# One sitting of value matmuls for every four heads, and fourteen slots of exponentials

## The diff under test

The boundary of the sittings moves from units 3, 7 and 9 to unit 9 alone: the 16 value matmuls of a group are issued together, in the order of the key tiles 0, 1, 2, 3, after the tenth exponential. The place of that sitting in the plan is that of the third before. `PT` has 14 slots in place of 8, so the exponentials of four more units may be written before the sitting is over. The accumulation in PSUM starts at key tile 0, as before, and is closed at key tile 3.

```diff
-PT_SLOTS = 8
-QUAD_ENDS = (3, 7, 9)
+PT_SLOTS = 14
+QUAD_ENDS = (9,)
 QUADS = len(QUAD_ENDS)
 N_PV = GROUPS * QUADS
...
                         for kt, hh, u, c in sorted(parts):
                             ins = pe.matmul(ps[32 * hh:32 * hh + 32, BANK_O + grp % 2, kt * P:S], lhsT=va[a][:, kt, 4 * grp + hh, :],
-                                            rhs=PT[:, u % PT_SLOTS, c:c + (T - kt) * P], start=quad == 0, stop=quad == QUADS - 1)
+                                            rhs=PT[:, u % PT_SLOTS, c:c + (T - kt) * P], start=kt == 0, stop=kt == T - 1)
```

## The computation

```python
xn = _layernorm(x)
qkv = xn @ w_qkv.T + b_qkv                       # q, k, v: (8, 16, 512, 8)
scores = einsum('bhqd,bhkd->bhqk', q, k) / sqrt(8)
scores = scores + where(k <= q, -(q - k), -1e30)
probs = softmax(scores, axis=-1)
out = einsum('bhqk,bhkd->bhqd', probs, v)        # the sum that the change regroups
x = x + out.reshape(8, 512, 128) @ w_out.T + b_out + ffn(xn)
```

## Baseline

| | |
|---|---|
| time, median of 3 runs (lowest to highest) | 1257.0 us (1254.84 to 1260.45) |
| profiled execution: its time, its span | 1244.2 us, 1242.5 us |
| TensorE busy, weight loads | 1023.4 us (82%), 667.0 us (54%) |
| VectorE busy | 772.8 us (62%) |
| ScalarE busy | 472.0 us (38%) |
| granted TensorE clock, mean | 0.909 |

### Its profile

The page is one execution under the profiler, slowest core; times in us unless marked ns, Lnnn a source line. Parts: engine busy times, 40 slices in busy tenths (PEclk is TensorE's granted clock), DMA queues, the critical chain, the costliest instruction groups (busy, mean ns, idle before and its releaser), DMA issues. The chain is left out here.

```text
span 1242.5 us, 23097 instructions
## 1 busy us (share of the span) xinstructions
PE 1023.4 (82%) x7827; PEld 667.0 (54%) x7882; DVE 772.8 (62%) x2109; ACT 472.0 (38%) x829; POOL 44.5 (4%) x56
## 2 busy tenths in 40 slices
PE   1478897989798999829889898979898777699997
PEld 1224544444444455423556575656566456488886
DVE  6487775777577757167474656646564967565553
ACT  0115563647364745706234342415243211122321
POOL 4100000000000000010000000000000000000000
PEclk8579999999899999959899999989899885799998
DMA  7322303031212210000000000000000000000000
GB/s 178 81 53 42 67 15 70 27 55 40 45 38 45 54 28 3 1 1 3 1 2 1 1 3 1 1 3 2 1 1 4 1 1 1 1 10 17 8 17 17
DMA packets 34943, 29.13 MB, mean 23 GB/s; under 512 B 5248, under 2 KB 33632, under 8 KB 34816
## 3 DMA queue, kind: packets, MB, share of 16 engines
q1 hardware_dynamic: 30400, 23.84, 8.5%
q10 hardware_dynamic: 4416, 3.67, 1.1%
HBM read 18.10 MB, written 8.45 MB: 21 GB/s over the span
## 5 line engine op out<-in xcount | busy, mean ns | idle before, releaser
L654 DVE TENSOR_REDUCE l_mx<-ps 128x1 f32<-128x512 f32 (+3 forms) x352 | 214.3, 639 | 81.9 <-PE ps L492 77.6
L585 ACT ACTIVATE l_PT<-ps 128x512 f32<-128x512 f32 x320 | 181.2, 596 | 94.3 <-PE ps L512 90.8
L488 PE MATMUL ps<-l_kS,l_qS 128*128 128x256 bf16 (+3 forms) x489 | 124.4, 311 | 21.8 <-DVE l_mx L654 12.4
L508 PE MATMUL ps<-l_qS,l_kS 128*128 128x128 bf16 (+3 forms) x480 | 110.9, 300 | 0.4 <-ACT l_PT L585 0.2
L488 PEld LDWEIGHTS ps<-l_kS,l_qS 128*128 128x128 bf16 x512 | 44.4, 99 | 107.6 <-DVE l_mx L654 62.7
L492 PE MATMUL ps<-maskb,identb 128*128 128x128 bf16 (+2 forms) x352 | 88.9, 253 | 7.6 <-DVE l_mx L654 6.6
L512 PE MATMUL ps<-maskb,identb 128*128 128x256 bf16 (+1 forms) x320 | 81.7, 255 | 10.6 <-issue 5.7
L526 PE MATMUL ps<-l_PT,l_va 128*32 128x512 f32 (+3 forms) x1024 | 88.7, 442 | 1.7 <-ACT l_PT L585 1.7
L1164 PEld LDWEIGHTS ps<-l_lv,l_PT 128*128 128x128 f32 x512 | 65.2, 204 | 21.0 <-issue 14.5
L1164 PE MATMUL ps<-l_lv,l_PT 128*128 128x65 f32 x512 | 66.7, 287 | 6.8 <-issue 3.5
L508 PEld LDWEIGHTS ps<-l_qS,l_kS 128*128 128x128 bf16 x512 | 45.0, 100 | 48.8 <-issue 13.5
(11 more groups left out here) (285 smaller groups left out, 1875.7 us busy)
## 6 DMA issues: line engine op xcount, KB each, us to landing
by_feature<-l_part SPq DMA_DIRECT2D x16, 384.0 KB, 2.5
l_qS<-by_feature SPq DMA_DIRECT2D x96, 64.0 KB
l_kS<-by_feature SPq DMA_DIRECT2D x96, 64.0 KB
out_dram<-xs SPq DMA_DIRECT2D x8, 256.0 KB, 2.3
w<-in_L_ffn_W_dram ACTq DMA_DIRECT2D x2, 256.0 KB, 11.4
nat<-in_L_ffn_wkv_heavy_dram SPq DMA_DIRECT2D x1, 512.0 KB, 10.4
xs<-in_L_attn_x_dram SPq DMA_DIRECT2D x1, 512.0 KB, 12.6
wkvl<-in_L_ffn_wkv_light_dram ACTq DMA_DIRECT2D x1, 512.0 KB, 7.7
```

The costliest lines, as they stand in the source:

```text
L488: pe.matmul(ps[:, n % 2, x * N:(x + 1) * N], lhsT=q[:, h, qt * P:(qt + 1) * P], rhs=k[:, h, 0:N], start=x == 0, stop=False)
L508: pe.matmul(ps[:, bank, c:c + N], lhsT=kS[a][:, h, kt * P:(kt + 1) * P], rhs=qS[a][:, h, kt * P:S], start=c == 0, stop=False)
L585: act.activation(PT[:, n % PT_SLOTS, :], ps[:, BANK_S + n % SLOTS, :], ACT.Exp).then_inc(exped, 1)
L654: dve.tensor_reduce(mx[:, grp % 2, qt, heads[0]:heads[-1] + 1], ps[:, n % 2, 0:len(heads) * (qt + 1) * P].rearrange("p (h k) -> p h k", h= ...
```

## Forecast, written ahead of the run

The prediction took TensorE to set the pace in layer 0, with VectorE close behind. From 1257 us it took off 9 us and added 3 us, for 1251 us, between 1239 and 1265.

## Measured

Run time went up by 1.4%.

| | before | changed |
|---|---|---|
| time, median of 6 runs (lowest to highest) | 1255.53 us (1248.21 to 1260.45) | 1276.93 us (1264.79 to 1290.7) |
| ratio | 1 | **1.0141**, interval 1.009 to 1.0192 |
| profiled execution: its time, its span | 1244.2 us, 1242.5 us | 1285.33 us, 1283.6 us |
| TensorE busy (share of its span) | 1023.4 us (82%) | 1040.0 us (81%) |
| VectorE busy | 772.8 us (62%) | 771.5 us (60%) |

The change made the kernel 1.4% slower, some 18 us. The changed kernel's profiled execution is one of its two slowest, which the ratio leaves out (the two medians above, which hold them, stand 1.017 apart), and that of before is a quick one. So the traces are used for the kind of wait and where it lies, and sizes are taken from the ratios.

A forecast was written before the change was run, and what follows sets the result against it.

The forecast's parts named there:

- 9 us won: Layer 0, TensorE: two value sittings removed in each of 32 groups, 64 x 0.14 us of fill and drain saved.
- 3 us given back: Layer 0: part of the work removed where VectorE is nearly full becomes TensorE waiting for it; estimated cost 3 us.
- The length of the sitting: Layer 0, TensorE: a group's 1,280 columns take 2.29 us in one sitting against about 2.57 us in three.
- VectorE's short stock of scores: Two PSUM banks give VectorE about 1.1 us of reductions, so a 2.29 us sitting starves it for 1.2 us or more.
- turns into a wait: The first sitting lay where VectorE is nearly full; part of what is removed there makes TensorE wait for VectorE.
- the strongest other way: VectorE sets each group's first half: removal gains nothing, the long sitting adds some 0.4 us, 14 us in all; slower 0.24.

## Review

### Why the prediction was wrong

The forecast was 1251 us, 0.5% faster, as 9 us won less 3 us given back; the change measured 1.4% slower.

**The main cause is the place, not the length.** Merging the sittings also moved four fifths of a group's value work (1,024 of 1,280 columns, 2.0 us) from its first and middle part to its end. The measurement that shows it keeps the three short sittings and crowds them where the one sitting stands, with one unit of each kind of scores between them. Compared in kernels where a wait for a DMA had been taken out of both, the crowding alone cost 1.5% (1.0089 against 0.9937, give or take 0.5%), 19 us, or 0.6 us a group. In the first half of a group VectorE has the long reductions and the splitting of the maxima, and holds TensorE up: with the sittings gone from there TensorE stands 0.51, 0.23 and 0.42 us before three units of the maxima's scores. A value sitting there costs TensorE, in part, time in which it would wait anyway. Taken out, it leaves a wait, and its work is paid in full at the end, while VectorE stands. In 340 us the crowding raised the wait of TensorE's matmuls for reductions from 7.6 to 19.7 us (of its loads from 35.6 to 56.5), and VectorE's wait for scores from 53.3 to 67.9. The 12.1 us that the matmuls waited more are near what the batches of that stretch took longer: 5.6 batches, each 61.0 us in place of 58.6, are 13 us. The granted clock parts neither these two kernels (0.96 and 0.97 in that stretch) nor the changed kernel from before: its four counted executions had a mean of 0.896 to 0.920, those of before 0.894 to 0.927.

**The forecast gain came out, within wide bounds.** A sitting's own 0.14 us of fill and drain was read from two sittings of different width, and 64 of them summed to 9 us. One sitting against three crowded in the same place was 0.6% faster (1.0029 against 1.0089), 7.5 us; with intervals of some 0.4% on each ratio, that is anything from 1 to 14 us. The length of the sitting was right too: forecast 2.29 us, and 2.29 us in the trace. That the array has to empty between the two kinds of matmul (128x128, and four groups of 32 columns) is what the Trainium skill says in "TensorEngine Tiling (Array Packing)", section "Key Properties": a change of tiling mode drains TensorE. It gives no time for it, and no run here parts it from the rest of the 0.14 us.

**The step that failed is "I estimate 3 us given back".** The prediction named VectorE's short stock of scores, found that it had already waited behind the middle sitting, and took the extra for small. It also said that part of what is removed in the first half "turns into a wait", and named as the strongest other way that the removed sitting gives nothing there while the long one adds, some 0.4 us a group, for 1271 us. That is the way it went: the term measured 19 us where 3 were put, by itself enough to turn the sum (1257 - 9 + 19 = 1267 us). That rival's own sum was wrong, though: the 0.72 us that it adds (2.29 less 1.57) already hold the saved overhead, and taking off 0.28 us counts it twice. By its premise it should have stood at 23 us more, 1280 us. Measured, one sitting against three with the DMA's wait taken out of both cost 0.9%, 12 us or 0.36 us a group, so the removed work was hidden only in part. That the rival's 1271 us lie near the measured time (1.4% above 1257 are 1275) is in part luck. The evidence was in the two waits that the prediction names first: VectorE waiting 55.4 us for TensorE, and TensorE's loads 36.4 us for VectorE, in one stretch. Here they stood for two engines that lead in turn within a group, where a sum of one engine's work alone doesn't hold.

**What it left out is a chain through ScalarE.** ScalarE's copy of the third group's maxima waits until the second group's DMA has landed; the last exponential of the batch's fourth group stands behind it in the same queue. In the changed kernel's trace it waited 16.4 us there in 340 us, against 5.8 us before, and the sitting, which needs all ten exponentials, was held up by as much as 3.45 us and then ran mostly at the lower clock, 3.99 us in place of 2.29. With three sittings the middle one ran during such a wait (315.98 to 316.99 us, with the copy waiting from 315.07 to 318.27), and only the short last one was held up, by 1.74 us. A second buffer for the transposed maxima (so that the copy need not wait) won 1.1% with one sitting (1.0141 to 1.0029) and 0.6% with three (1 to 0.9937). The difference, 0.5%, would fill the account (1.5 less 0.6 plus 0.5 is 1.4%), but the intervals of the four ratios don't hold it apart from nothing: how much of the loss is this chain is open.

**Stock.** A third PSUM bank for the scores of the maxima didn't bring the one sitting nearer to three: 1.1% apart with it (0.9875 against 0.977), 0.9% without, where the intervals leave each some 0.5 to 1% open. With it TensorE waits less for reductions in the kernel of one sitting than in that of three (6.0 against 17.2 us in the loads' rows), and more for exponentials at the sitting (10.4 against 2.8 us). So the late place seems to be dear through either partner: with two banks through the reductions, where the crowded sittings showed no wait for exponentials at all, and with three banks also through the exponentials. The share of each with three banks was not measured. Fourteen slots with the sittings left as they were measured 0.9985 (0.9958 to 1.0011): no part of them in it shows, as forecast.

### What to carry to other kernels

Before merging bursts on the leading engine, look at each place a burst is taken from: where that engine would wait for a partner anyway, part of the burst is hidden, and moving it can make it cost in full (here 0.6 of the 2.0 us moved per group). Overheads saved are easily read from a trace (here 0.14 us a burst, in keeping with what was measured); what the filler hid is read only from the waits of both engines, stretch by stretch. And where a burst comes to depend on the last of many inputs, follow the queue that makes that input for anything in front of it that waits on a DMA.

### What the runs showed of the hardware

- A DMA of 12 KB issued at 327.69 us, right after thirteen of 24 to 64 KB from the same queue, landed at about 336.3 us: 8.6 us, taking the start of the copy that waited for it as its landing. In six batches of the kernel before, the copy that waits for it stood 0.3 to 3.2 us; in the changed one, 1.0 to 4.2 us.
- The granted clock was 1.00 up to TensorE's pause of 3.45 us, 0.57 over the 4.0 us of the sitting behind it, and 1.00 after. The length of the pause alone doesn't tell what follows: elsewhere in the same trace the sitting behind a pause of 2.31 us took its usual 2.36 us of busy time at 1.00, and the one behind a pause of 1.77 us took 3.77 us at 0.61.
